# The experts' down projection as three cross products of float32r parts

### What does this kernel compute?

```python
def body(acc, xs):
    wgu, wd, w_e = xs                     # 2I x H, H x I, a weight per row; H = 256, I = 64
    g, u = jnp.split(jnp.dot(h, wgu.T), 2, axis=-1)
    eo = jnp.dot(jax.nn.silu(g) * u, wd.T)
    return (acc + eo * w_e[:, None], None)
expert_out, _ = lax.scan(body, jnp.zeros_like(h), (gate_up_proj, down_proj, comb.T))
```

### What does the change do?

The high part of the down weights is made by GpSimd into eight slots (a room that the attention no longer uses), the low part by GpSimd beside the low part of the gate weights. ScalarE's copy out of PSUM now writes float32r (the high part of the activations), and VectorE subtracts that from the PSUM bank (the low part). TensorE makes six products a quad.

```diff
+        down_high = sb("down_high", [P, DOWN_SLOTS, 2 * D], F32R)
...
             inverse_deviation(d_var, d_root)
             g.wait_ge(d_root, 1)
             nc.gpsimd.tensor_scalar(minus_rstd[:], rstd[:], -1.0, 0.0, ALU.mult, ALU.add).then_inc(d_root, 1)
+
+            for q in range(QUADS):
+                g.wait_ge(e_in[q], 16)
+                if q >= DOWN_SLOTS:
+                    g.wait_ge(down_done, q - DOWN_SLOTS + 2)
+                own(nc.gpsimd.tensor_scalar(down_hi(q), quad(q)[:, GW:QW], 1.0, 0.0, ALU.mult, ALU.add))
+                nc.gpsimd.tensor_tensor(down_lo(q), quad(q)[:, GW:QW], down_hi(q).bitcast(F32), ALU.subtract
+                                        ).then_inc(d_parts_ready, 1)
...
-                    nc.scalar.copy(actT[n % 2][:].rearrange("p c t -> p (c t)"), src[:, 0:2 * P]).then_inc(actT_sb, 1)
+                    nc.scalar.copy(actT_hi[n % 2][:].rearrange("p c t -> p (c t)"), src[:, 0:2 * P]).then_inc(actT_sb, 1)
...
                         pe.wait_ge(actT_sb, n - 1)
+                    if n >= 3:
+                        pe.wait_ge(act_lo_ready, n - 2)
...
-                for c in range(2):
-                    at = GW + c * D
-                    last = nc.tensor.matmul(acc, actT[n % 2][:, c], quad(n - 1)[:, at:at + D], start=False,
-                                            stop=(n == QUADS and c == 1))
+                q = n - 1
+                pe.wait_ge(d_parts_ready, q + 1)
+                products = [(actT_hi, w(q), c) for c in range(2) for w in (down_hi, down_lo)]
+                products += [(actT_lo, down_hi(q), c) for c in range(2)]
+                for i, (a, w, c) in enumerate(products):
+                    if i == 4:
+                        pe.wait_ge(act_lo_ready, n)
+                    last = nc.tensor.matmul(acc, a[n % 2][:, c], w[:, c * D:(c + 1) * D], start=False,
+                                            stop=(n == QUADS and i == 5))
                 last.then_inc(down_done, 1)
...
+            def split_act(n):
+                dve.wait_ge(actT_sb, n + 1)
+                if n >= 3:
+                    dve.wait_ge(down_done, n - 1)
+                nc.vector.tensor_tensor(actT_lo[n % 2][:].rearrange("p c t -> p (c t)"), bank[4 + n % 2][:, 0:2 * P],
+                                        actT_hi[n % 2][:].rearrange("p c t -> p (c t)").bitcast(F32), ALU.subtract
+                                        ).then_inc(act_lo_ready, 1)
+
             for n in range(QUADS + 1):
                 weigh(n)
+                if n >= 2:
+                    split_act(n - 1)
                 if n in SPLIT_AT:
                     dve.wait_ge(e_hi_ready, 2 * (SPLIT_AT[n] + 1))
                     split_low(nc.vector, SPLIT_AT[n], 0, GW).then_inc(e_lo_dve, 1)
+            split_act(QUADS)
```

More of the change, by code:

```diff
@@ L69 @@
 HI_SLOTS = 9
+DOWN_SLOTS = 8
 AHEAD = 5
@@ L333, in flamingo_core @@
         ident = const("ident")
-        probs_all = sb("probs_all", [P, 4, 2 * T])
+        with ExitStack() as room:
+            probs_all, probsT_all = (room.enter_context(nc.sbuf_tensor(n, shape, F32)) for n, shape in
+                                     (("probs_all", [P, 4, 2 * T]), ("probsT_all", [P, 4, 2, KT, P])))
+        down_high = sb("down_high", [P, DOWN_SLOTS, 2 * D], F32R)
         probs = [probs_all[:, s].rearrange("p (j t) -> p j t", j=2) for s in range(4)]
-        probsT_all = sb("probsT_all", [P, 4, 2, KT, P])
         probsT = [probsT_all[:, s] for s in range(4)]
@@ L431, in flamingo_core @@
             actT_shared = rsb("actT_shared", [EI, P])
-            actT = [rsb(f"actT{k}", [P, 2, P]) for k in range(2)]
+            actT_hi, actT_lo = ([rsb(f"actT_{part}{k}", [P, 2, P], F32R) for k in range(2)] for part in ("hi", "lo"))
             hT_hi, hT_lo = (rsb(f"hT_{part}", [P, KD, P], F32R) for part in ("hi", "lo"))
@@ L442, in quad_hi, with down_hi, down_lo @@
             return hi_slots[q % HI_SLOTS]
+        def down_hi(q):
+            return down_high[:, q % DOWN_SLOTS]
+        def down_lo(q):
+            return quad_lo(q)[:, GW:QW]
         def split_chunks(q):
@@ L495, in flamingo_core @@
             sem(n) for n in ("gate_ready", "silu_done", "act_ready", "actT_ready", "actT_sb", "down_done", "x4_done"))
+        d_parts_ready, act_lo_ready = sem("d_parts_ready"), sem("act_lo_ready")
         e_hi_ready, e_lo_pool, e_lo_dve, hT_hi_ready, hT_lo_ready = (
```

### What did one profiled run look like?

One profiled execution on the slowest core, in us unless ns is written; L12 is line 12 of the kernel. 1 busy time (PEld: TensorE's weight loads), 2 busy tenths in 40 slices (PEclk: granted clock), 3 DMA queues, 4 the chain that ended last, 5 costly groups with the idle time before them and its releaser, 6 DMA issues.

```text
span 121.6 us, 2777 instructions; the slowest of 8 cores (120.2 to 121.6 us)
## 1 busy us (share of the span) xinstructions
PE 113.8 (94%) x967; PEld 82.4 (68%) x967; DVE 82.5 (68%) x201; ACT 77.2 (63%) x192; POOL 55.0 (45%) x97
## 2 busy tenths in 40 slices
PE   5999999799798999999999999899999999999990
PEld 2345667555477877777776763777888888888880
DVE  0765998676974658998987543475688877888321
ACT  4265899997993266378448731673977678774420
POOL 5660599989803027999999798300000000000000
PEclk9999999999999999999999999999999999999999
DMA  3899999999999999999999999810000000000001
GB/s 104 182 308 315 320 357 294 364 328 309 317 355 313 352 326 327 306 334 338 340 325 354 336 342 335 297 67 0 8 0 0 0 0 0 0 0 5 0 0 43
DMA packets 6493, 25.23 MB, mean 207 GB/s; under 512 B 720, under 2 KB 1616, under 8 KB 6224
## 3 DMA queue, kind: packets, MB, share of 16 engines
q1 hardware_dynamic: 6192, 24.89, 62.8%
q10 hardware_dynamic: 288, 0.16, 0.5%
HBM read 24.92 MB, written 0.13 MB: 206 GB/s over the span
## 4 chain that ended last, share of the span: by engine, by line
PE 72%; DMA 9%; POOL 8%; DVE 4%; issue 2%; ACT 1%; SPq 1%; DVEq 0%
PE pair_bank L1311 19%; PE pair_bank L1336 11%; PE pair_bank L916 10%; DMA w_raw<-w 9%; PE pair_bank L913 7%; PE pair_bank L1229 4%; PE pair_bank L1241 4%; PE pair_bank L1256 3%; PE pair_bank L1325 3%; PE pair_bank L931 2%; PE pair_bank L1186 2%; POOL mout L593 2%; PE pair_bank L1204 2%; POOL mout L588 2%; POOL mout L597 1%
## 5 line engine op out<-in xcount | busy, mean ns | idle before, releaser
L1597 DVE TENSOR_TENSOR act_u<-silu,pair_bank 128x256 f32<-128x256 f32 x16 | 6.7, 420 | 9.0 <-ACT silu L881 8.2
L881 ACT ACTIVATE silu<-pair_bank,rstd 128x256 f32<-128x256 f32 (+1 forms) x17 | 7.8, 464 | 6.9 <-PE pair_bank L1311 6.8
L661 POOL TENSOR_TENSOR own_cos<-own_cos,partner_sin 128x384 f32<-128x384 f32 x8 | 8.0, 1000 | 7.3 <-DVE partner_sin L1539 7.2
L820 ACT ACTIVATE probs_all<-pair_bank,lneg 128x256 f32<-128x256 f32 x16 | 7.5, 471 | 3.9 <-DVE lneg L1543 3.8
L981 PE MATMUL pair_bank<-filler 128*128 128x512 bf16 x24 | 8.5, 521 | 1.3 <-POOL filler L547 1.3
L891 ACT COPY actT<-pair_bank 128x256 f32<-128x256 f32 x16 | 6.0, 374 | 4.6 <-PE pair_bank L1325 3.6
L449 POOL TENSOR_TENSOR own_low<-own_quads,w_high 128x256 fp32r<-128x256 f32 x12 | 8.5, 729 | 0.0
L748 ACT ACTIVATE probs_all<-masked,negmax 128x256 f32<-128x256 f32 x16 | 6.8, 497 | 1.8 <-DVE negmax L1410 1.4
L667 POOL TENSOR_SCALAR probs_all<-probs_all,linv 128x256 f32<-128x256 f32 x16 | 7.5, 479 | 1.0 <-DVE linv L1549 1.0
L1555 DVE COPY probsT_all<-pair_bank 128x512 f32<-128x512 f32 x8 | 5.5, 688 | 2.6 <-PE pair_bank L1241 2.6
L1600 DVE TENSOR_TENSOR act_w<-act_u,comb 128x256 f32<-128x256 f32 x16 | 6.8, 425 | 0.5
(11 more groups left out here) (257 smaller groups left out, 328.1 us busy)
## 6 DMA issues: line engine op xcount, KB each, us to landing
fold_raw<-experts SPq DMA_DIRECT2D x6, 768.0 KB, 24.2
fold_raw<-fold_w SPq DMA_DIRECT2D x8, 512.0 KB, 16.8
query_raw<-query_w SPq DMA_DIRECT2D x8, 448.0 KB, 18.1
own_quads<-experts SPq DMA_DIRECT2D x4, 768.0 KB, 19.4
query_raw<-experts SPq DMA_DIRECT2D x4, 768.0 KB, 25.6
w_raw<-w SPq DMA_DIRECT2D x2, 1024.0 KB, 11.9
w_raw<-experts SPq DMA_DIRECT2D x2, 768.0 KB, 21.5
par<-params SPq DMA_DIRECT2D x1, 640.0 KB, 17.1
```

The source lines that it names most:

```text
L661: nc.gpsimd.tensor_tensor(own_cos[p % 2][:], own_cos[p % 2][:], partner_sin[p % 2][:], ALU.add).then_inc(roped, 1)
L820: last = nc.scalar.activation(probs[p % 4][:, j], pair_bank[scores_pair(p)][:, j, 0:T], ACT.Exp, bias=lneg[:, h:h + 1], accum_out=lsum[:, ...
L881: nc.scalar.activation(silu[n % 2][:, 0:w], bank[n % 4][:, 0:w], ACT.Silu, scale=rstd[:]).then_inc(silu_done, 1)
```

### How fast was the old version?

| | |
|---|---|
| time, median of 3 | 123.07 us (122.64 to 123.33) |
| the profiled execution | 123.41 us, span of its slowest core 121.6 us |
| TensorE, VectorE, ScalarE, GpSimd busy | 94%, 68%, 63%, 45% |
| granted TensorE clock | 1.000 on all cores |
| down projection of one quad and of the next begin | 102.29 and 104.78 us |
| GpSimd's last instruction begins | 77.50 us |
| the last product of the down projection ends | 118.78 us |

### What was expected?

TensorE was taken to set the pace in the experts' stage: 2.4 us saved over 16 quads, less 0.5 for waits, is 1.9 of 123.07, so 121.2 us, 8 times in 10 between 119.9 and 123.0.

### What happened to the run time?

The edit cost 4.4% of the run time.

| | time, median | ratio to the kernel before, 95% interval |
|---|---|---|
| before, in the same comparison | 122.89 us | |
| after | 128.34 us | 1.0436 [1.0397, 1.0474] |

The account below looks back on a forecast made before the run.

Parts of the forecast that it names:

- Six float32r products for the four records of the float32 ones: TensorE's down projection in the experts' stage: 0.72 us a quad in place of 0.87, saving 2.4 us over 16 quads.
- VectorE's added operation: One more 128x256 operation from PSUM, 0.42 us a quad; VectorE falls about 1.1 us behind over 11 quads, mostly absorbed.
- What is added lies beside that path, with little room: Experts' stage: VectorE's 2.44 us and GpSimd's about 2.4 us a quad run beside TensorE's new period of 2.34.
- all waits together: Allowance of 0.5 us taken off the saving for TensorE's waits on parts made by other engines.
- The way to a slower kernel: GpSimd at 2.65 us a quad beside busy VectorE: last parts ready at 120.2 us, time about 125.0; slower: chance 0.16.

### Why was the prediction wrong?

**The main cause.** The change puts GpSimd operations that read SBUF beside VectorE operations that read two inputs from SBUF, and the two kinds run one at a time. Per quad (four experts, one turn of TensorE's loop) VectorE's split of the gate weights into high and low part (1.22 us) and its multiplication by the rows' weights (0.42) and GpSimd's copy (0.61) and subtraction (1.30) of the down weights then stand in one line. Their records add up to 3.55 us, less 0.57 by which they overlap at the four hand-overs, and the quad takes 2.98 us where it took 2.49. With the copy and subtraction alone added to the kernel before, unread by anyone, it took 128.46 us, as long as the changed kernel (128.34, and 122.89 before the change). In the changed kernel with memsets of about the same total length in their place (2.01 us a quad for 1.96), which read nothing, it took 120.43 us. That it is the second SBUF input that matters on VectorE's side is read from the rows and not tested by a run: beside GpSimd's subtraction the VectorE operations with one input from PSUM keep their 0.41 us. The Trainium skill, "SBUF — State Buffer", section "Who interferes with whom", says that a VectorE instruction with two SBUF inputs contends with a GpSimd instruction that reads SBUF but not with one that only writes it; the trace agrees: 1.06 us for 0.42 beside the subtraction, 0.43 beside the memsets.

**Six float32r products for the four records of the float32 ones: right.** They were forecast at 0.12 us apart, 0.72 a quad, and 2.34 us for TensorE's period. With the memsets in place of GpSimd's reads they took 0.71, and the period was 2.33. The 2.4 us that this was to save are about what that kernel gained (120.43 for 122.92 us).

**VectorE's added operation: its own length right, its effect mis-sized.** VectorE was forecast to need 2.44 us a quad against TensorE's 2.34, and so to fall behind by 0.1 us a quad. Beside the memsets its list from one split to the next took 2.26 us, as neighbouring records overlap, and it kept up. Leaving the new subtraction out of the changed kernel saved next to nothing (128.21 us for 128.34).

**"What is added lies beside that path, with little room": this step failed.** It took each engine's rows one by one, 2.44 us for VectorE and about 2.4 for GpSimd, and compared each with TensorE's period, as if two engines' budgets could be spent side by side; all waits together were put at 0.5 us. Taking GpSimd's reads out of the changed kernel was worth 7.9 us. GpSimd's rows were from a stretch where VectorE was busy for 1.01 of 2.80 us, with inputs from PSUM (0.697 us for each subtraction of 256 columns), so they couldn't show what happens beside VectorE operations on two SBUF inputs. Undisturbed, GpSimd needed even less than forecast, 1.96 us a quad (from the first copy at 77.63 to the second at 79.59 in the trace of the changed kernel); in company it took 2.98.

**The way to a slower kernel** was named as GpSimd at 2.65 us a quad beside a busy VectorE, with 125.0 us; the 2.65 came from no row. The direction is what happened. But this path made TensorE wait for GpSimd's last parts only, whereas the trace shows the loss in each quad, and on TensorE as a wait of 0.27 us for VectorE's split, after the split itself had slipped.

### What carries over to other kernels?

An idle engine is not free room when its operations shut out those of a busy one: add up, per period, VectorE's operations with two SBUF inputs and GpSimd's operations that read SBUF, as if they were one engine's list, and compare that sum with the period (here 3.55 us of records became a period of 2.98, against the 2.33 that TensorE took by itself). Before moving work to GpSimd, run it with nobody reading its results: here that alone showed the whole loss. An operation of VectorE that takes one of its inputs from PSUM (0.41 us), and one of GpSimd that only writes (a memset of 0.53 us), stayed out of the queue.

### What did the runs show of the hardware?

The hold-up is invisible as a wait: the operation counts as busy from its start. The sixteen records of the multiplication by the rows' weights grew from 6.8 to 16.7 us, and with the new work VectorE's busy share rose from 68% to 77% and GpSimd's from 45% to 76%; in the chain of waits the hold-up stands as "issue" (0.81 us in each quad). The sign of it is a mean duration that changes on a line that the diff left alone, 1,046 ns for 425.

Who pays depends on who comes second. In the changed kernel the multiplication came second to GpSimd's subtraction and paid 0.64 us a quad (1.06 for 0.42), and that subtraction came second to the split and paid 0.83 (2.13 for 1.30). With GpSimd's subtraction cut into two one-input copies VectorE paid next to nothing, and GpSimd, held up by the splits, fell to 3.5 us a quad, for which TensorE stood idle for 5.5 us in all. That the time was the same within 0.4 us (127.95 for 128.34) is chance: another engine was waited for. The Trainium skill, "SBUF — State Buffer", section "SBUF: two separate sides", says that of two such instructions the one that starts first keeps the shared ports for its whole instruction while the other stands still; that fits the subtraction that started 0.31 us into a 1.30 us split and ended 1.14 us after the split's end.
